# Attention's layer norms spread over VectorE and GpSimd, with other slots for the opening, the weight loads and the last store

## The diff under test

- `ln1b` (the scaling of x before attention) and the residual sum of the layer norm after attention go from DVE to GpSimd; the statistics and `out_scale` stay on DVE. Their slots change: statistics of the next batch at slots 3 and 4 instead of 10 to 13, GpSimd's part at 5 and 12, the statistics of the batch before at 8, 10 and 11, its scaling at 12.
- The transposes of the next batch's x go from slots 20 and 21 to 19 and 20; both `x_high` and `x_low` stand in slot 21, the first of each ahead of that slot's exponential work.
- `normal` stands earlier in its slot, except in slot 21.
- The projection weights lie in memory by quad of heads, so the feed-forward weights that take their place are loaded (`LOADS`) and counted (`COUNTS`) from slot 223 and 228 on, not from 246 and 249; the first two flags are summed at slots 246 and 257, not 254 and 261.
- In the opening the first weights are split ahead of x, and the small scale tables are made after it.
- At the end each tile of the last batch has a PSUM bank, a root and a wait of its own, and the output is stored from SyncE in two parts, three tiles and one.

```diff
@@ module
-FLAG_AT = (NU - 2, NU + 5)
+FLAG_AT = (246, 257)
@@ bank_plan
-        if b + 1 < B and i % 32 in (20, 21):
-            order.append((("x", 2 * (b + 1) + i % 32 - 20), i))
+        if b + 1 < B and i % 32 in (19, 20):
+            order.append((("x", 2 * (b + 1) + i % 32 - 19), i))
...
-        last[bank], free[bank] = user, i + n / len(order) + (user[0] == "qk")
+        last[bank], free[bank] = user, i + n / len(order) + {"qk": 1, "x": 1.5 if i >= 0 else 0}.get(user[0], 0)
@@ module, new
+def free_quad(q, Q):
+    q.wait_ge("v", 4 * (Q + 1))
+    q.wait_ge("qk", NT * (Q + 1))
@@ module, copy_at
+LOADS = (223, 226, 227, 231, 234, 235, 239, 242, 243, 247, 250, 251) + tuple(NU + 3 + n for n in range(10))
+COUNTS = (228, 230, 231, 238, 243, 244, 246, 247, 248, 252, 253, 254)
...
-    n, r = divmod(i - 10, 10)
+    n, r = divmod(i - 11, 8)
@@ load_at
-def load_at(i):
-    n = i - NU + 10 if i < NU + 2 else i - NU + 9
-    return n if i != NU + 2 and 0 <= n < PIECES else None
@@ count_at
-def count_at(i):
-    n = i - NU + 7
-    return n if 0 <= n < FIRST[2] else None
@@ module, new
+def last_bank(M, b, t):
+    if b == B - 1:
+        return (M.WB + M.TB)[t][:, 0:256]
+    return M.WB[t // 2][:, (t % 2) * 256:(t % 2) * 256 + 256]
@@ sync_program, loop
-        if 0 <= pb < B - 1 and i32_ == 15:
+        if 0 <= pb < B - 1 and i32_ == 16:
...
+    for t0, t1 in ((0, NT - 1), (NT - 1, NT)):
+        q.wait_ge("x2", NT * (B - 1) + t1)
+        e.dma_start(M.out[B - 1][:, t0:t1, :], M.xv[:, (B - 1) % 2, t0:t1, :]).then_inc(S["last"], 16)
@@ pool_program, new
+    def ln1b(b, t):
+        q.wait_ge("rd", b + 1)
+        e.tensor_scalar(M.xt[:, t, :], M.xt[:, t, :], M.mv[:, t, 0:1], M.rd[:, t:t + 1],
+                        ALU.subtract, ALU.mult).then_inc(S["xn"])
+    def add_x(b, t):
+        q.wait_ge("yn", NT * b + t + 1)
+        q.wait_ge("xr", 16 * (b + 1))
+        e.tensor_tensor(M.xr[:, t, :], M.xr[:, t, :], M.y[:, t, :], ALU.add).then_inc(S["x1r"])
@@ pool_program, new
+    def last_root(t):
+        q.wait_ge("ve4", B + t)
+        e.tensor_tensor(M.rd2[:, t:t + 1], M.ve2[:, t:t + 1], M.half[:, 0:1], ALU.pow).then_inc(S["rd4"])
@@ pool_program, slot loop and end
+        if b + 1 < B and i32_ == 5:
+            norm_root(b + 1)
+        if i % 4 == 1 and 0 <= i // 4 - 2 < NP:
+            o_high(i // 4 - 2)
+        if b + 1 < B and i32_ in (5, 12):
+            for t in (0, 1) if i32_ == 5 else (2, 3):
+                ln1b(b + 1, t)
+        if 0 <= pb < B - 1 and i32_ == 12:
+            for t in range(NT):
+                add_x(pb, t)
...
-        if i % 4 == 1 and 0 <= i // 4 - 2 < NP:
-            o_high(i // 4 - 2)
+        if 0 <= pb < B - 1 and i32_ == 11:
+            out_root(pb)
...
-        if 0 <= pb < B - 1 and i32_ == 9:
-            out_root(pb)
-        if b + 1 < B and i32_ == 13:
-            norm_root(b + 1)
...
-    out_root4(B - 1)
-    store(B - 1)
+    for t in range(NT):
+        last_root(t)
...
-    q.wait_ge(f"store{(B - 1) % 2}", 16 * (B // 2))
+    q.wait_ge(f"store{(B - 1) % 2}", 16 * (B // 2 - 1))
+    q.wait_ge("last", 32)
@@ act_program / load_piece
-        (free0 if layer < 2 else free2 if layer == 2 else free3)(q)
+        if layer < 2:
+            free_quad(q, NQ - 4 + n // 3)
+        else:
+            (free2 if layer == 2 else free3)(q)
@@ act_program, opening and slot loop
+    split_w(0)
+    split_w(1)
...
-    split_w(0)
-    split_w(1)
...
+        if b + 1 < B and i % 32 == 21:
+            x_high(b + 1, 0)
+            x_high(b + 1, 1)
...
-        if b + 1 < B and i % 32 in (20, 21):
-            x_high(b + 1, i % 32 - 20)
...
-        if load_at(i) is not None:
-            load_piece(load_at(i))
+        if i in LOADS:
+            load_piece(LOADS.index(i))
@@ vector_program
-    e.memset(M.eq[:, :, :, :, :].rearrange("p a b c d -> p (a b c d)"), 1.0).then_inc(S["eq"])
-    q.wait_ge("es", 1)
-    for j in range(2):
-        q.wait_ge("eq", 1)
-        e.tensor_copy(M.eq[:, :, j, 0, :], M.es[:, :].rearrange("p (a b d) -> p a b d", a=4, b=2)[:, :, j, :]
-                      ).then_inc(S["eq"])
-    e.tensor_scalar(M.sh[:, :], M.es[:, :], -1.0, TOP, ALU.mult, ALU.add).then_inc(S["sh"])
-    q.wait_ge("sh", 1)
-    e.tensor_scalar_min(M.sh[:, :], M.sh[:, :], 0.0).then_inc(S["sh"])
+    def scales():
+        e.memset(M.eq[:, :, :, :, :].rearrange("p a b c d -> p (a b c d)"), 1.0).then_inc(S["eq"])
+        q.wait_ge("es", 1)
+        for j in range(2):
+            q.wait_ge("eq", 1)
+            e.tensor_copy(M.eq[:, :, j, 0, :], M.es[:, :].rearrange("p (a b d) -> p a b d", a=4, b=2)[:, :, j, :]
+                          ).then_inc(S["eq"])
+        e.tensor_scalar(M.sh[:, :], M.es[:, :], -1.0, TOP, ALU.mult, ALU.add).then_inc(S["sh"])
+        q.wait_ge("sh", 1)
+        e.tensor_scalar_min(M.sh[:, :], M.sh[:, :], 0.0).then_inc(S["sh"])
@@ vector_program / split_w
-        e.tensor_tensor(M.wl[:, k, qd, :], M.stage[n], M.wh[:, k, qd, :].bitcast(f32),
+        e.tensor_tensor(M.wl[:, qd, k, :], M.stage[n], M.wh[:, qd, k, :].bitcast(f32),
@@ vector_program / finish2
-    def finish2(b, t):
+    def out_scale(b, t):
...
+    def finish2(b, t):
+        out_scale(b, t)
@@ vector_program / finish4
-        q.wait_ge("w3", NT * b + NT)
+        q.wait_ge("w3", NT * b + (t + 1 if b == B - 1 else NT))
...
-        e.tensor_tensor(M.yf[:, t, :], M.WB[t // 2][:, (t % 2) * 256:(t % 2) * 256 + 256], M.s3b[:, :],
-                        ALU.mult).then_inc(S["wy"])
+        e.tensor_tensor(M.yf[:, t, :], last_bank(M, b, t), M.s3b[:, :], ALU.mult).then_inc(S["wy"])
...
-        if t == NT - 1:
+        if b == B - 1:
+            q.wait_ge("ln4b", NT * b + t + 1)
+            e.tensor_scalar_add(M.ve2[:, t:t + 1], M.mv2[:, t, 1:2], EPS).then_inc(S["ve4"])
+        elif t == NT - 1:
@@ vector_program / finish4b, then opening, slot loop and end
-        q.wait_ge("rd4", b + 1)
+        q.wait_ge("rd4", b + 1 + (t if b == B - 1 else 0))
...
+    split_w(0)
...
+    split_w(1)
...
-    split_w(0)
-    split_w(1)
-    for t in range(NT):
-        if t:
-            head_scale(t - 1)
+    scales()
+    head_sums(0)
+    for t in range(1, NT):
...
+        head_scale(t - 1)
...
+        early = i % 4 == 1 and i32_ != 21
+        if b + 1 < B and i32_ == 21:
+            x_low(b + 1, 0)
...
+        if early and 0 <= n - 3 < NP:
+            normal(n - 3)
+        if 0 <= pb < B - 1:
+            for t in {8: (0, 1), 10: (2,), 11: (3,)}.get(i32_, ()):
+                finish(pb, t)
+            if i32_ == 12:
+                for t in range(NT):
+                    out_scale(pb, t)
+        if b + 1 < B:
+            for t in {3: (0,), 4: (1, 2, 3)}.get(i32_, ()):
+                ln1(b + 1, t)
+            if i32_ == 21:
+                x_low(b + 1, 1)
...
-        if i % 4 == 1 and 0 <= n - 3 < NP:
+        if i % 4 == 1 and not early and 0 <= n - 3 < NP:
...
-        if 0 <= pb < B - 1:
-            if i32_ in (8, 9):
-                finish(pb, 2 * (i32_ - 8))
-                finish(pb, 2 * (i32_ - 8) + 1)
-            if i32_ in (11, 12, 13, 14):
-                finish2(pb, i32_ - 11)
-        if b + 1 < B:
-            if i32_ in (10, 11, 12, 13):
-                ln1(b + 1, i32_ - 10)
-            if i32_ in (16, 17, 18, 19):
-                ln1b(b + 1, i32_ - 16)
-            if i32_ in (20, 21):
-                x_low(b + 1, i32_ - 20)
...
-        if count_at(i) is not None:
-            count_piece(count_at(i))
-        if i in FLAG_AT:
-            flag(FLAG_AT.index(i))
+        if i in COUNTS:
+            count_piece(COUNTS.index(i))
+        if i - 1 in FLAG_AT:
+            flag(FLAG_AT.index(i - 1))
...
-    for t in range(NT):
+    finish4(B - 1, 0)
+    for t in range(1, NT):
...
-    for t in range(NT):
-        finish4b(B - 1, t)
+        finish4b(B - 1, t - 1)
+    finish4b(B - 1, NT - 1)
@@ tensor_program / x_turn
-        q.wait_ge("xn", NT * b + NT)
...
+            q.wait_ge("xn", NT * b + t + 1)
@@ tensor_program / project
-                d = e.matmul(ps, l[:, k, xs], r[:, k, qd, c0:c1], start=k == 0 and n == 0, stop=k == 1 and n == 2,
+                d = e.matmul(ps, l[:, k, xs], r[:, qd, k, c0:c1], start=k == 0 and n == 0, stop=k == 1 and n == 2,
@@ tensor_program / last_tiles
-            ps = M.WB[t // 2][:, (t % 2) * 256:(t % 2) * 256 + 256]
+            ps = last_bank(M, b, t)
@@ tensor_program, slot loop
-        if b + 1 < B and i % 32 in (20, 21):
-            x_turn(b + 1, i % 32 - 20)
+        if b + 1 < B and i % 32 in (19, 20):
+            x_turn(b + 1, i % 32 - 19)
@@ attention_memory
-    M.wh = sb("wh", [128, 2, 4, 768], f32r)
-    M.wl = sb("wl", [128, 2, 4, 768], f32r)
+    w = sb("w", [128, 4, 2, 2, 768], f32r)
+    M.wh, M.wl = w[:, :, 0, :, :], w[:, :, 1, :, :]
```

(2 more changed lines are left out.)

## The program it belongs to

```
def block(x):                        # x [8, 512, 256]
    n = layernorm(x)                 # no weight, eps 1e-5
    q, k, v = heads(n @ w_q), heads(n @ w_k), heads(n @ w_v)   # 16 heads of 64
    q, k = l2norm(q) * exp(scale), l2norm(k)
    a = softmax(q @ k.T) @ v
    x = x + layernorm(merge(a) @ w_out + b_out)
    n = layernorm(x)
    h = silu(n @ w1.T * s1) * (n @ w2.T * s2)                  # 1024 wide
    h = gelu(h @ h1.T * t1)
    h = gelu(h @ h2.T * t2)
    return x + layernorm(h @ w3.T * s3)                        # w1, w2, h1, h2, w3 in -1, 0, 1
```

## Baseline

| what | value |
| --- | --- |
| time, median of 3 runs | 1832.87 us (1832.2 to 1836.94) |
| profiled execution | 1833.3 us, span 1831.3 us, mean granted clock 0.984 |
| busy share PE, DVE, ACT, POOL | 94%, 66%, 55%, 23% |
| PE busy of 150 us, five stretches from 250 to 1000 us | 142.7 to 143.9 us |
| 20 to 45 us | PE busy 14.20 us, granted clock 0.80 |
| 45 to 65 us | PE busy 19.48 us, granted clock 0.91 |
| 1075 to 1120 us (attention gives way to feed-forward) | PE busy 37.53 us, granted clock 0.92 |
| 1120 to 1790 us (feed-forward) | PE busy 652.07 us, granted clock 0.99 |
| GpSimd's copy of a 128x512 tile (`nh`), page | 964 ns |
| GpSimd's power of a 128x8 tile (`rs`), page | 1674 ns |
| first matmuls of PE | transposes at 12.10 us, projections at 17.44 us |
| last store of the output | 512 KB, 2.9 us from issue to landing |

### Profiler output for the unedited kernel

One profiled execution on the slowest core, in us unless ns is written; L12 is line 12 of the kernel. 1 busy time (PEld: TensorE's weight loads), 2 busy tenths in 40 slices (PEclk: granted clock), 3 DMA queues, 4 the chain that ended last, 5 costly groups with the idle time before them and its releaser, 6 DMA issues.

```text
span 1831.3 us, 24639 instructions
## 1 busy us (share of the span) xinstructions
PE 1718.0 (94%) x8584; PEld 1424.6 (78%) x8584; DVE 1200.3 (66%) x2086; ACT 1011.8 (55%) x1349; POOL 423.4 (23%) x499
## 2 busy tenths in 40 slices
PE   4999999999999999999999997899999999999997
PEld 3777777778778778778878875687888888888886
DVE  4677777787787787787787777754454545445453
ACT  2877777777777777777777774323232231323231
POOL 3333423433423423433433420000000000000000
PEclk8999999999999999999999998999999999999998
DMA  3534535535535535544544447500000000000000
GB/s 120 126 93 123 126 99 127 122 99 127 122 99 127 122 98 128 133 107 120 122 106 119 100 113 199 159 2 1 24 1 24 24 1 23 1 24 1 23 5 20
DMA packets 73329, 151.44 MB, mean 83 GB/s; under 512 B 27888, under 2 KB 28144, under 8 KB 73200
## 3 DMA queue, kind: packets, MB, share of 16 engines
q1 hardware_dynamic: 65424, 122.35, 27.8%
q10 hardware_dynamic: 6624, 23.21, 4.2%
q0 software_dynamic: 1152, 4.19, 0.6%
HBM read 56.91 MB, written 20.19 MB: 42 GB/s over the span
## 4 chain that ended last, share of the span: by engine, by line
PE 73%; DVE 12%; ACT 6%; issue 5%; DMA 2%; SPq 1%; POOL 1%; ACTq 0%; DVEq 0%; POOLq 0%
PE bank L1014 14%; PE pair L1092 12%; PE pair L1093 12%; PE bank L956 11%; PE bank L1028 5%; PE pair L998 4%; PE pair L997 4%; DVE work L693 3%; PE pair L1083 3%; DVE Pl L677 3%; PE pair L1084 3%; ACT P L470 2%; PE bank L1121 2%; PE bank L983 2%; PE bank L1122 2%
## 5 line engine op out<-in xcount | busy, mean ns | idle before, releaser
L1014 PE MATMUL bank<-Ph,V 128*128 128x512 f32 x1024 | 372.7, 405 | 46.0 <-DVE Pl L677 44.7
L1092 PE MATMUL pair<-hh,f 128*128 128x512 f32 x1024 | 399.7, 390 | 3.0 <-DVE hl L792 2.4
L1093 PE MATMUL pair<-hl,f 128*128 128x512 f32 x1024 | 398.6, 389 | 0.0
L470 ACT ACTIVATE P<-pair,sh 128x1024 f32<-128x1024 f32 x256 | 286.4, 1119 | 185.5 <-PE pair L998 134.0
L677 DVE TENSOR_TENSOR Pl<-P,Ph 128x1024 fp32r<-128x1024 f32 x256 | 311.7, 1218 | 1.2 <-ACT Ph L475 0.3
L1014 PEld LDWEIGHTS bank<-Ph,V 128*128 128x128 f32 x1024 | 194.7, 190 | 118.7 <-issue 75.0
L515 ACT ACTIVATE hr<-pair,ct 128x512 f32<-128x512 f32 x128 | 88.3, 690 | 353.3 <-PE pair L1093 353.3
L475 ACT ACTIVATE Ph<-P 128x1024 fp32r<-128x1024 f32 x256 | 271.6, 1061 | 8.1
L1092 PEld LDWEIGHTS pair<-hh,f 128*128 128x128 f32 x1024 | 192.2, 188 | 46.5 <-DVE hl L792 6.3
L1093 PEld LDWEIGHTS pair<-hl,f 128*128 128x128 f32 x1024 | 192.2, 188 | 39.7
L360 POOL TENSOR_TENSOR rs<-ss,half 128x8 f32<-128x8 f32 x128 | 214.3, 1674 | 10.7
(11 more groups left out here) (102 smaller groups left out, 2834.5 us busy)
## 6 DMA issues: line engine op xcount, KB each, us to landing
stack<-turned SPq DMA_DIRECT2D x128, 384.0 KB, 4.3
stack<-turned SPq DMA_DIRECT2D x128, 256.0 KB, 4.6
work<-rows SPq DMA_DIRECT2D x128, 128.0 KB, 2.9
f<-raw ACTq DMA_DIRECT2D x22, 512.0 KB, 4.7
raw<-in_h ACTq DMA_DIRECT2D x16, 512.0 KB, 4.2
xt<-in_x SPq DMA_DIRECT2D x8, 512.0 KB, 8.2
xr<-in_x SPq DMA_DIRECT2D x8, 512.0 KB, 4.3
x<-xr SPq DMA_DIRECT2D x8, 512.0 KB, 3.2
```

The lines of the kernel that those rows point to most:

```text
L470: e.activation(M.P[:, i % 2, :], M.SB[i % 2][:, :], ACT.Exp, bias=M.sh[:, h:h + 1]).then_inc(S["exp"])
L1014: d = e.matmul(M.OB[:, :], v, p[:, u % 3, j * 512:(j + 1) * 512], start=jt == 0 and m == 0, stop=jt == 3 and m == 2)
L1092: e.matmul(ps, w, M.hh[src][:, k, :].bitcast(to), start=k == 0, stop=False)
L1093: d = e.matmul(ps, w, M.hl[src][:, k, :].bitcast(to), start=False, stop=k == KH - 1)
```

## A guess before measuring

TensorE was taken to bound attention, with only its waits to win. Terms 9 - 3 + 7 + 6 + 3 + 1.5 = 23.5 us, less some 3 us for collisions, gave 1812 us, range 1799 to 1825.

## Timing with the edit

Change in run time: -3.3%.

| | median us | runs | ratio to before, 95% interval |
| --- | --- | --- | --- |
| before, on the same chip | 1832.53 | 1831.36 to 1836.94 | |
| after | 1772.86 | 1769.24 to 1776.43 | 0.967 [0.9643, 0.9697] |

The change makes the kernel 3.3% faster, 60 us, and the forecast of 1812 us with a range from 1799 us was far too careful. The profiled executions have spans of 1831.3 and 1769.4 us, 61.9 us apart. Marks that both timelines have cut this difference up: the first scores matmul of a batch (its starts are 44.63 and 999.65 us in batches 0 and 7 before, 35.88 and 947.60 after), and the first and the last start of a product with the 1024-wide hidden weights.

A forecast was written before the change was run, and what follows sets the result against it.

The forecast's parts named there:

- Work off VectorE: Attention batches: two layer norm pieces leave VectorE, 23 us over seven batches, of which 7 of the 29.8 us waits count.
- collisions between the new slots: Whole kernel: some 3 us subtracted from the summed gain of 23.5 us for collisions that new slots bring.
- Transposes of x one slot earlier: Attention, slot 21: 9 of 11.8 us of waits for x's low half won; 3 may return as waits for P.
- The opening: Start of the kernel, where projections begin 5.3 us after the transposes: a gain of 1.5 us.
- From attention to feed-forward: Between attention and feed-forward, TensorE busy 37.5 of 45 us: counting weights earlier spreads VectorE's load, worth 3 us.
- The end: Last matmul to store's issue, 8.9 us: only the last tile is left, about 3.3 us, and a smaller store; gain 6 us.
- The way to a slower kernel: GpSimd's six pieces in slot 12 delay copy and head roots; TensorE waits 4 us a batch: 1842 us, slower at 0.04.

## Review

### Why the prediction missed

The measured gain was 60 us where 20 were forecast. The main cause of the gain, and of the miss, is VectorE's queue ahead of the low half of P. P is the tile of exponentials that each slot (half a head) makes; VectorE subtracts its rounded half to get the low one, and TensorE's value products wait for that in every slot. VectorE works in the order of its program, and the change took work (parts of two layer norms) and waiting (for ScalarE's squares) out from before that result, and the two help each other. With the layer norms and the step that scales the attention output undone together, the seven batches took 943.9 us, against 911.7 with the change: 32.2 of the 43.3 us won there, and 1806.4 against 1772.9 us in all with the scale tables of the opening put back too. TensorE's listed waits for the low half went from 13.9 to 33.9 us.

- **The move of `normal` was given nothing. This is the step that failed.** The forecast counted the layer norms and the transposes in the batches and passed over `normal`, the step that scales the attention output by its sums, which the diff puts ahead of other work in its slot, with GpSimd's copy of its result ahead of the head roots. With both moves undone the kernel took 1786.5 instead of 1772.9 us, and the batches 15.5 us more, the largest single part. The 1.4 us step now fills a wait of VectorE for ScalarE's squares of 1.55 us. The rows to price it were in the trace: VectorE idle for the squares for 94.8 us in all, and TensorE waiting 33 times for the low half of P. Its waits as listed would still have priced it too low: with both moves undone they were only 1.1 us more, as most of the stops are too short to be listed.
- **Work off VectorE: 7 us forecast, 10.3 measured.** With the layer norms put back on VectorE in their old slots the kernel took 1782.4 us. 1.6 of the 10.3 us are a fall of the granted clock in the first batch whose link to the layer norms isn't shown. The mechanism was right, and that the engine is what counts was shown by keeping the new slots but not GpSimd: 1781.0 us.
- **Three us were taken off for collisions between the new slots; the interplay had the other sign.** Undone together, the layer norms and the two moves around `normal` cost the batches 32.2 us, undone one at a time 10.3 and 15.5. The missing 6.4 us come from slot 15 of a batch, which takes 8.2 us where the two parts would add up to 6.8. There TensorE waits 2 us, and in three of six batches its granted clock falls behind the wait, which costs another 1.5 us each time, 4.5 us in all. The forecast added parts that share one queue.
- **Transposes of x one slot earlier: 9 less 3 us forecast, 9.0 measured.** With them and the splits of x put back the kernel took 1782.4 us, and the wait of seven times 1.7 us was there again. The waits for P that were expected to come back did: 13.9 us with the change against 10.2 with this part undone. What the forecast lacked is that slots 21 and 22 got 2.3 us a batch shorter, more than the wait of 1.7, against 1.0 us that slots 19 and 23 gave back.
- **The opening: 1.5 us forecast, 8.7 measured.** The term was sized by the distance between transposes and projections alone, and that distance shrank much as forecast, from 5.3 to 3.7 us. But the transposes also start 2.6 us earlier (9.48 instead of 12.10 us), and from the first projection to the first scores it takes 22.7 us instead of 27.2. With the scale tables put ahead of the first layer norm again, the first scores came 2.3 us later. The rest, 6.4 us, was not isolated; the trace shows the splits of the first weights no longer behind those of x, and a granted clock of 0.93 instead of 0.80 from 20 to 45 us.
- **From attention to feed-forward: 3 us forecast, 3.1 measured** (5.3 up to the first hidden product, 2.2 given back in the first 90 us of the hidden products). It was read from the two traces and not isolated, so that the number fits may be luck. The stretch that won 5.3 us took 164.8 to 167.5 us in all six kernels with something undone, against 171.8 before, so none of the parts undone there made it.
- **The end: 6 us forecast, 6.9 measured,** from the last hidden product to the end of the span, with 2.9 us for the last tile where 3.3 were forecast, and a last store that lands 1.0 us sooner. It was read from the two traces; it took 14.8 us in every kernel that kept it.
- **The way to a slower kernel, a late GpSimd, did not happen.** Its six pieces of slot 12 take 7.5 us in a row (214.66 to 222.18 us in batch 1), as thought, but the copy that follows comes 0.6 us behind them, when VectorE has its input ready, and then GpSimd is idle for 3.1 us before the next head root (a power that VectorE needs to normalise q and k). The cost that did appear is VectorE slowed beside it, 1.22 to 1.80 and 1.39 to 2.37 us.

The sum lacked some 41 us: 15.5 for `normal` and the copy, 9.4 for the interplay and the 3 us taken off, 7.2 in the opening, 3.3 for the layer norms, 3.0 for the transposes, 1 at the end, and 2.1 that no part accounts for. These 2.1 us are what 15.5 + 10.3 + 6.4 + 9.0 leave of the batches' 43.3; 1.5 of them may be the one fall of the clock more that the kernel before has than the one with layer norms and `normal` undone.

### What to carry to other kernels

Where an engine that is busy only 66% of the time delivers a piece in every slot to the one that bounds the kernel, price every instruction that stands ahead of that piece in its queue, and every wait of that queue. Here an independent step of 1.4 us, put into a wait of 1.55, brought the piece 1.4 us earlier, and the kernel 13.7 us in all. Compare the lengths of equal slots and not only the listed waits, since many stops of 0.2 us don't appear there. Judge a reordering by all queues that it touches; undone on one engine alone it cost 35 us, on both 14. Parts that relieve the same queue must not be summed one by one, since the last to go may be the one that makes the bounding engine wait long enough for its clock to fall.

### What the runs showed of the hardware

- A GpSimd sum of a 128x256 fp32 tile took 0.74 us, and 1.72 us when it started during VectorE's 128x1024 subtraction of two SBUF tiles; that subtraction took 1.80 us instead of 1.22. Means over the kernel are 1.10 us for the sum and 1.62 for the scaling, where VectorE took 0.43 and 0.41.
- Waits of 2.0 to 2.1 us in the same slot of equal batches were followed by 1.2 GHz in four of six batches of the kernel before and by 2.4 GHz in the other two, one of which had waited as long as any (2.08 us). What decides between them was not found.
